# Attention on one core: the rounded keys' write to memory put ahead of the query parts' writes

### What is the reference?

```python
q = (x @ Wq).reshape(B, T, H, hd).transpose(0, 2, 1, 3)
k = (x @ Wk).reshape(B, T, H, hd).transpose(0, 2, 1, 3)
v = (x @ Wv).reshape(B, T, H, hd).transpose(0, 2, 1, 3)
attn = jnp.einsum('bhqd,bhkd->bhqk', q, k) * scale
...
attn0 = jnp.where(mask, 0.0, attn).reshape(1, B * H, T, T)
attn = lax.conv_general_dilated(attn0, kernels, window_strides=(1, 1), padding=((K1 // 2, K1 // 2), (K2 // 2, K2 // 2)), feature_group_count=B * H, dimension_numbers=('NCHW', 'OIHW', 'NCHW')).reshape(B, H, T, T)
attn = jnp.where(mask, -jnp.inf, attn)
p = jax.nn.softmax(attn, axis=-1)
out = jnp.einsum('bhqk,bhkd->bhqd', p, v)
```

### Which lines change?

SyncE's writes of a unit's rounded keys are taken out of `write_low` into a function of their own, which waits for each part by itself. It is called ahead of `write_high` of the unit's first query half: in group 0 for unit 1, in groups 2 and 4 for units 2 and 3, and there also ahead of `load_q1(nxt, 1)`.

```diff
                 sp.wait_ge(qlo_ready, n + 1)
                 sp.dma_start(qs_d[1, u, :, :, half * QB:(half + 1) * QB], qlo[:].bitcast(F32)).then_inc(qlo_out, 16)
-                if half == 0 and u:
-                    sp.wait_ge(khilo_ready, 2 * u)
-                    sp.dma_start(ks_d[0, u], khi[:].bitcast(F32)).then_inc(k_out, 16)
-                    sp.dma_start(ks_d[1, u], klo[:].bitcast(F32)).then_inc(k_out, 16)
+
+            def write_k(u):
+
+                for part, t in enumerate((khi, klo)):
+                    sp.wait_ge(khilo_ready, 2 * u - 1 + part)
+                    sp.dma_start(ks_d[part, u], t[:].bitcast(F32)).then_inc(k_out, 16)
...
                     if half_in(g) is not None:
+                        if half_in(g) % 2 == 0:
+                            write_k(half_in(g) // 2)
                         if nxt % 2:
                             load_q1(nxt, 1)
                         write_high(half_in(g))
...
                 if g == 0:
+                    write_k(1)
                     write_high(2)
                     write_low(2)
```

### What did one profiled run look like?

One profiled execution on the slowest core, in us unless ns is written; L12 is line 12 of the kernel. 1 busy time (PEld: TensorE's weight loads), 2 busy tenths in 40 slices (PEclk: granted clock), 3 DMA queues, 4 the chain that ended last, 5 costly groups with the idle time before them and its releaser, 6 DMA issues. The chain is left out here.

```text
span 1048.4 us, 17071 instructions
## 1 busy us (share of the span) xinstructions
PE 868.4 (83%) x5208; PEld 622.3 (59%) x5208; DVE 632.3 (60%) x1715; ACT 421.8 (40%) x743; POOL 487.9 (47%) x487
## 2 busy tenths in 40 slices
PE   5658449898999999999999621899999999999992
PEld 2346225455555555555655420787897888789991
DVE  6962466685788676866740188473755647375424
ACT  0422202243354434434354342365455546544440
POOL 6111090289999895910110101245465555557541
PEclk8786756698999899999997665899999999999996
DMA  8060265147475728483510681123153224415414
GB/s 281 22 156 24 73 168 113 41 138 195 96 196 124 184 66 219 108 190 83 99 37 11 232 300 55 38 85 116 58 165 102 62 73 139 153 58 164 158 62 141
DMA packets 89023, 125.37 MB, mean 120 GB/s; under 512 B 25315, under 2 KB 55782, under 8 KB 88806
## 3 DMA queue, kind: packets, MB, share of 16 engines
q1 hardware_dynamic: 79590, 99.96, 34.7%
q0 software_dynamic: 8832, 24.13, 7.1%
q10 hardware_dynamic: 512, 0.13, 0.1%
HBM read 82.62 MB, written 41.44 MB: 118 GB/s over the span
## 5 line engine op out<-in xcount | busy, mean ns | idle before, releaser
L998 ACT ACTIVATE Pt<-spair 128x1024 f32<-128x1024 f32 (+1 forms) x192 | 154.9, 811 | 248.1 <-PE spair L1112 192.9
L1074 PE MATMUL ring<-K,Q 96*128 96x256 f32 (+3 forms) x377 | 157.4, 440 | 32.7 <-DMA Q<-q_parts_scratch 21.2
L1215 DVE CUSTOM_DVE_ANT_0 ring<-ring,max_mask 128x512 f32<-128x512 f32 (+3 forms) x281 | 141.6, 532 | 45.4 <-PE ring L1074 42.6
L1107 PE MATMUL spair<-Q,K 97*128 97x512 f32 (+3 forms) x384 | 155.6, 405 | 9.5 <-issue 5.6
L1738 POOL DMA_INDIRECT xd<-x_tokens,x_row x92 | 100.8, 1096 | 107.6 <-DVE x_row L2228 80.8
L1746 POOL DMA_INDIRECT y_tokens<-yo,y_row x92 | 97.0, 1055 | 110.1 <-ACT yo L1960 99.2
L1108 PE MATMUL spair<-Q,K 96*128 96x512 f32 (+3 forms) x384 | 141.7, 369 | 0.0
L2348 DVE TENSOR_TENSOR xTlo<-xb,xThi 128x256 fp32r<-128x256 f32 x92 | 39.0, 424 | 143.2 <-ACT xThi L1991 142.8
L1074 PEld LDWEIGHTS ring<-K,Q 96*128 96x128 f32 x377 | 78.7, 215 | 76.9 <-DVE mx L1215 31.4
L1107 PEld LDWEIGHTS spair<-Q,K 97*128 97x128 f32 x384 | 80.2, 209 | 44.2 <-issue 24.5
L1979 ACT ACTIVATE h<-hb 128x512 f32<-128x512 f32 x92 | 55.0, 598 | 104.3 <-PE hb L1855 104.3
(11 more groups left out here) (352 smaller groups left out, 1712.1 us busy)
## 6 DMA issues: line engine op xcount, KB each, us to landing
Q<-q_parts_scratch SPq DMA_DIRECT2D x64, 384.0 KB, 6.3
K<-k_parts_scratch SPq DMA_DIRECT2D x96, 96.0 KB, 2.6
yg<-y_tokens SPq DMA_DIRECT2D x32, 256.0 KB, 3.4
q_parts_scratch<-qhi SPq DMA_DIRECT2D x8, 768.0 KB, 4.1
q_parts_scratch<-qlo SPq DMA_DIRECT2D x8, 768.0 KB, 4.7
w1lo<-in_w1T SPq DMA_DIRECT2D x8, 512.0 KB, 8.9
w2lo<-in_w2T SPq DMA_DIRECT2D x8, 512.0 KB, 9.2
x_tokens<-xn SPq DMA_DIRECT2D x4, 1024.0 KB, 4.7
```

The costliest lines, as they stand in the source:

```text
L998: nc.scalar.activation(Pt[:, n % 2, 2 * pair:2 * pair + 2, off:QB], spair[pair][:, :, off:QB], ACT.Exp).then_inc(p_ready, 1)
L1074: last = nc.tensor.matmul(bank[:, 0:hi - lo], Q1[0:MROW, slot, qt * P:(qt + 1) * P], K[0:MROW, slot, lo:hi], start=True, stop=True)
L1107: nc.tensor.matmul(bank[:, o:QB], K[:, slot, keys], Q1[:, slot, q0:q1], start=True, stop=False)
L1215: nc.vector.tensor_tensor_reduce(bank[:, 0:width], bank[:, 0:width], max_mask[:, QB - diag:QB - diag + width], 1.0, -BIG, ALU.add, ALU.max ...
```

### How long did it take before?

| | before |
|---|---|
| median of 3 runs | 1046.75 us (1044.39 to 1047.95) |
| profiled execution's own time | 1050.08 us |
| its span | 1048.4 us |
| PE busy | 868.4 us (83%) |
| VectorE busy | 632.3 us (60%) |
| GpSimd busy | 487.9 us (47%) |
| ScalarE busy | 421.8 us (40%) |
| mean granted TensorE clock | 0.881 |

### Did it help?

The edit cost 0.97% of the run time.

| | before | after |
|---|---|---|
| median | 1047.7 us (12 runs, 1042.04 to 1055.66) | 1057.14 us (12 runs, 1051.58 to 1064.79) |
| ratio, 95% interval | | 1.0097 [1.0066, 1.0128] |
| profiled execution's own time | 1050.08 us | 1064.63 us |
| its span | 1048.4 us | 1062.9 us |
| PE busy | 868.4 us | 882.7 us |

The kernel became slower by 9.4 us, outside the range that was forecast. TensorE is busy for longer with the same 5208 matmuls.

What follows compares the result with a forecast made beforehand. TensorE was taken to set the pace, busy 358.7 of the 380 us from 160 to 540, so only its own waits pay. Sum: 1046.75 - 0.7 = 1046.0 us, range 1041.5 to 1050.5.

Steps and rivals of the forecast that it cites:

- The stall of 3.34 us for the low keys: Group 1, TensorE until 242.46: goes with the early first write; with half clock behind it, some 6 us of room.
- GpSimd's query half: Same group, high half loaded from 253.47, unmoved: TensorE comes 4 to 6 us early and waits; about 0.7 us gain left.
- the same low clock: Behind TensorE's new wait at the high query half's load: low clock expected again, as behind the old stall.
- The writes of the keys of units 2 and 3: Writes at 308.48 and 409.86 move to about 295.7 and 397.6; their loads aren't waited for, so they give nothing.
- The strongest way to the other side: Rows issued from 298.02, delayed by 1 MB more: two 2 us stalls plus low clock, 1057 us; slower had 0.17.

### Why was the prediction wrong?

The main cause is a transfer of 2 KB rows that the moved writes hold up. In groups 2 and 4 the keys' write, 1 MB, now goes out 2 us ahead of the moment at which ScalarE's queue places the row maxima in Q1. They land 6.5 to 6.8 us after the last issue, where it was 4.9 to 5.1 us before. Where the same writes were held back until the rows had landed, it took 4.5 to 4.9 us, and the whole kernel was back at the time of before, with a ratio of 0.9999 [0.9959, 1.0038]. TensorE needs the rows for the next scores, stands 1.79 and 2.08 us where it had stood 0.42 and 0.47 us, and then runs some 10 and 14 us at a granted clock of 0.50, which is 1.2 of 2.4 GHz. In the profiled executions groups 2 and 4 grow by 5.7 and 6.7 us, 12.4 in all; of this 2.4 us are idle time of TensorE and 10.0 us are the same matmuls at the lower clock. The medians of the two kernels lie 9.4 us apart.

Point by point:

- *The stall of 3.34 us for the low keys goes, and most of the gain can't be kept, because GpSimd's query half bounds the same group.* Right in the trace, though not in the place: TensorE was to stand 4 to 6 us at the load of that half. It stood 2.44 us before that, for exponentials that ScalarE makes only behind the rounding of that half, and 1.46 us at the load. Group 1 ended at 289.07 instead of 289.51. With the first write moved alone the kernel takes 1044.71 us against 1046.54, ratio 0.9962 [0.9932, 0.9993]: a gain of 0.7 to 7.1 us, where 0.7 had been forecast. That the same low clock would follow was right as well: group 1 of that run has stretches at 0.50 from 248 to 264.
- *The writes of the keys of units 2 and 3, moved ahead in groups 2 and 4, give nothing.* This is the step that failed: the sum put at nothing a term that measured 13.9 us, with an interval of 7.4 to 20.3 us. The forecast asked only whether anything waits for the moved keys or for the query load behind them, and weighed what else is in flight at that time only as the rival of the next point, not in the sum. With these two writes moved alone the kernel takes 1060.02 us against 1046.54, ratio 1.0133 [1.0071, 1.0194].
- *The strongest way to the other side: the rows are delayed by 1 MB more in flight, two stalls of 2 us, each with 3 us of low clock behind it, 1057 us.* This is what happened, at 1057.14 us. It was given as the rival, and slower had a chance of 0.17. That the size agrees within 0.2 us is partly luck: the waits grew by 1.37 and 1.61 us and not by 2, TensorE lost 4.1 and 5.9 us to the clock in the two groups of the profiled execution and not 3, and the clock does not fall in every execution. The row that should have raised the chance was the wait of 0.42 us that already stood ahead of those scores. That wait says that the rows had no slack. With the change they came 1.7 and 1.6 us later after the last issue, and the waits grew by nearly as much.
- *Is it the rows, and not the traffic as such?* With the writes of before, and the rows issued 4.7 us later, waits of 1.42 and 2.09 us came, and the kernel took 1057.0 us against 1044.75, ratio 1.0109 [1.002, 1.0199]. So late rows give a loss of this size without any moved write. That run also rounds the query half behind the rows; its trace shows no wait of TensorE for that. Putting the query load ahead of the keys did not help: 1056.34 us against 1046.54, ratio 1.0115 [1.0036, 1.0194].

What makes a small transfer on ScalarE's queue wait for a large one on SyncE's is not seen in the trace. By the Trainium skill, page "DMA: Bandwidth & Descriptors", section "Queues, rings and completion order", the two issuers' queues run on the same 16 DMA engines, and a transfer's signal lands only behind every earlier write of its engine, across its queues. The times from the last issue to the scores agree with that: 1.1 us with nothing else in flight, 3.1 to 5.1 us beside a query load, and 6.0 to 7.7 us in five of six cases beside keys as well, the sixth being 5.0 us. No run here separates the signal from the data.

How often the clock falls is open. In the profiled execution with the later writes alone it fell in group 2 and not in group 4, behind waits of 1.06 and 0.57 us; with the rows issued 1.5 us later it fell behind 0.33 and 0.87 us, and those groups grew by 8.9 us in all. The measured losses are medians and means over such cases.

### What carries over to other kernels?

Before a large transfer is moved to a place that looks idle, list the small transfers on all queues that will be in flight beside it, and look for one whose consumer already waits for it, however briefly. Moved writes can be tied to the landing of such a transfer: one more wait on SyncE took the loss away without giving up the new order. Where TensorE paces a kernel, a new wait of 2 us is to be priced with the slow stretch behind it, which here cost 4.1 and 5.9 us behind waits of 1.79 and 2.08 us, two to three times the wait itself.

### What did the runs show of the hardware?

What one stretch at the low clock costs can be read from identical work. Group 7's tail is the same in all kernels, with a wait of 1.43 or 1.44 us at its start, and no run changed anything in it. Its start and end in the kernel before, and then in the kernel with the query load ahead of the keys:

```profile
548.07 0.33 PE L1107 MATMUL spair<-Q,K 97*128 97x128 f32 x1 [1.43 <-ACT Pt L998]
...
581.24 0.63 PE L1084 MATMUL ring<-ident,oT 128*128 128x128 f32 x4 [0.80 <-ACT oT L1007]
```

```profile
558.33 0.33 PE L1112 MATMUL spair<-Q,K 97*128 97x128 f32 x1 [1.43 <-ACT Pt L1003]
...
585.44 0.63 PE L1089 MATMUL ring<-ident,oT 128*128 128x128 f32 x4 [0.80 <-ACT oT L1012]
```

That is 33.17 us with half clock from about 550 to 563.4, and 27.11 us at full clock throughout. Three more executions at full clock took 27.07 to 27.10 us, two more with such a fall 33.18 us, and the profiled one of the changed kernel 39.28 us (558.56 to 597.84), at half clock from about 558.7 to 586. So after one and the same wait the clock fell in four of eight executions and not in the others, and stayed low for 14 or 27 us while TensorE was busy nearly all the time: 0, 6.1 or 12.2 us. This goes into the scatter of the times above. Of the 14.5 us between the two profiled spans, 6.1 are this tail, which the change does not touch. By the Trainium skill, page "TensorE: Matmul & The Clock Gate", section "What's actually happening", the clock has just the two levels, and the point at which it rises varies from run to run because the gate runs free and does not start anew with the kernel. On the levels the rows agree, with 0.50 and 1.00 in all stretches that hold no change; on the point, they show that after the same wait the fall, too, comes in some executions and not in others.
